# A predicated copy picks each token's own slot, one spread product serves both slots, and ScalarE applies the fourth layer norm

**Profiler page.** One profiled execution on the slowest core, in us unless ns is written; L12 is line 12 of the kernel. 1 busy time (PEld: TensorE's weight loads), 2 busy tenths in 40 slices (PEclk: granted clock), 3 DMA queues, 4 the chain that ended last, 5 costly groups with the idle time before them and its releaser, 6 DMA issues.

```text
span 277.6 us, 7763 instructions
## 1 busy us (share of the span) xinstructions
PE 228.5 (82%) x2973; PEld 165.4 (60%) x2985; DVE 189.9 (68%) x400; ACT 150.1 (54%) x380; POOL 153.0 (55%) x220
## 2 busy tenths in 40 slices
PE   0658977898989998899899998898998988768353
PEld 0426845667766876756767767565566765544222
DVE  3982846133575375825885869989897699998971
ACT  3842398463576864567548565673735635243110
POOL 8266496478159308197039369475567367454521
PEclk9999999798899999999999999999999999968975
DMA  5402200000000000000000000000000000000000
GB/s 141 134 24 57 64 2 1 2 0 2 2 2 4 0 2 4 2 2 0 2 2 4 5 0 2 4 2 1 2 12 1 2 2 12 9 13 0 9 19 9
DMA packets 7890, 3.90 MB, mean 14 GB/s; under 512 B 2230, under 2 KB 7856, under 8 KB 7856
## 3 DMA queue, kind: packets, MB, share of 16 engines
q1 hardware_dynamic: 6272, 2.63, 3.5%
q10 hardware_dynamic: 1584, 0.79, 1.0%
HBM read 2.89 MB, written 0.52 MB: 12 GB/s over the span
## 4 chain that ended last, share of the span: by engine, by line
PE 53%; DVE 19%; issue 10%; POOL 8%; ACT 7%; POOLq 0%; ACTq 0%; DVEq 0%
PE pair L303 6%; PE pair L366 5%; PE pair L392 5%; PE pair L404 5%; PE pair L380 4%; DVE shift_f L1353 3%; PE pair L458 2%; PE pair L416 2%; ACT p_sb L1002 2%; PE pair L480 2%; PE pair L328 2%; ACT px L1062 2%; POOL ln_rstd L628 2%; DVE pair L1365 2%; PE pair L243 2%
## 5 line engine op out<-in xcount | busy, mean ns | idle before, releaser
L1325 DVE TENSOR_REDUCE comb<-pair 128x8 bf16<-128x1024 f32 x32 | 37.8, 1225 | 25.8 <-PE pair L343 25.7
L1002 ACT ACTIVATE p_sb<-pair 128x1024 f32<-128x1024 f32 x32 | 31.5, 1020 | 10.7 <-PE pair L370 10.7
L710 POOL TENSOR_TENSOR q_bf<-q_sb,selT 128x512 bf16<-128x512 f32 x16 | 18.3, 1155 | 17.1 <-issue 8.6
L719 POOL TENSOR_TENSOR q_slot<-q_sb,selT 128x512 f32<-128x512 f32 x16 | 18.2, 1155 | 11.7 <-ACT selT L833 11.7
L1353 DVE TENSOR_REDUCE shift_f<-pair 128x8 f32<-128x1024 f32 x16 | 18.8, 1218 | 2.1 <-PE pair L444 2.1
L1062 ACT ACTIVATE px<-pair 128x1024 f32<-128x1024 f32 x16 | 16.2, 1023 | 6.8 <-PE pair L469 6.7
L1365 DVE TENSOR_SCALAR pair<-pair 128x1024 f32<-128x1024 f32 x16 | 19.3, 1225 | 0.5 <-PE pair L458 0.5
L366 PE MATMUL pair<-q_slot,k_sb 32*128 32x256 f32 x256 | 18.5, 401 | 1.3 <-issue 0.6
L380 PE MATMUL pair<-p_sb,v_sb 128*32 128x256 f32 x256 | 17.2, 384 | 0.7 <-ACT k_sb L833 0.4
L404 PE MATMUL pair<-w_rec,spread_rows 128*128 128x128 f32 x128 | 16.1, 279 | 0.9 <-ACT p_sb L1002 0.8
L392 PE MATMUL pair<-p_sb,den_rows 128*32 128x128 f32 x512 | 16.4, 283 | 0.0
(11 more groups left out here) (257 smaller groups left out, 611.8 us busy)
## 6 DMA issues: line engine op xcount, KB each, us to landing
out_dram<-result SPq DMA_DIRECT2D x8, 64.0 KB, 1.6
wq_load<-in_L_ffn_wq_dram ACTq DMA_DIRECT2D x1, 256.0 KB, 2.9
wk_load<-in_L_ffn_wk_dram ACTq DMA_DIRECT2D x1, 256.0 KB, 3.4
wv_sb<-in_L_ffn_wv_dram ACTq DMA_DIRECT2D x1, 256.0 KB, 4.1
wo_sb<-in_L_ffn_wo_dram SPq DMA_DIRECT2D x16, 16.0 KB
x_sb<-in_x_dram SPq DMA_DIRECT2D x1, 256.0 KB, 3.8
x_sb<-in_x_dram SPq DMA_DIRECT2D x1, 192.0 KB, 3.0
c_sb<-in_ctx_dram SPq DMA_DIRECT2D x1, 192.0 KB, 3.8
```

The costliest lines, as they stand in the source:

```text
L710: pool.tensor_tensor(q_bf[:, b % 2, slot], q_sb[:, b % 2], selT[:, b, slot, :].unsqueeze(1).to_broadcast([P, G, P]), ALU.mult).then_inc(s[ ...
L1002: act.activation(p_sb[:, 2 * gp + r].rearrange("p k a t -> p (k a t)"), pair_row[home["s", b, gp][r]], ACT.Exp).then_inc(s["exp_s"], 1)
L1325: dve.tensor_reduce(comb[:, b % 2, slot, 2 * r:2 * r + 2, :, 0].rearrange("p i g -> p (i g)"), pair[home["mx", b, slot][r]][:].rearrange(" ...
```

**Old kernel.**

| what | value |
|---|---|
| time, median of 3 runs | 280.01 us (279.73 to 280.26) |
| the profiled execution: its time, its span | 279.5 us, 277.6 us |
| TensorE busy (matmul) | 228.5 us, 82% of the span |
| VectorE busy | 189.9 us, 68% |
| GpSimd busy | 153.0 us, 55% |
| ScalarE busy | 150.1 us, 54% |
| mean granted TensorE clock | 0.954 of full speed |

**Reference program.**

```python
# layer 2: four experts, each token goes to its two best (S = 128 tokens a batch here, 16 heads of 8)
probs = softmax(x @ router_w + router_b);  top2 = top_k(probs, 2)
for e in range(4):                      # over the tokens routed to e
    q, k, v = xg @ wq[e] + bq[e], xg @ wk[e] + bk[e], xg @ wv[e] + bv[e]
    att = softmax(where(valid, q @ k.T * 0.5, -1e9))     # by head
    out[tokens] += probs[tokens, e] * ((att @ v) @ wo[e] + bo[e])
# layer 4: feed-forward on values rounded to fp4 by blocks of 16
xq = fp4(layernorm(x));  h = silu(xq @ fp4(w_gate).T) * (xq @ fp4(w_up).T);  y = fp4(h) @ fp4(w_down).T
```

**Patch.** ScalarE copies only slot 0's half of a value bank to the new tile `own`; VectorE then overwrites it with slot 1's half, read from the bank, on the rows where `selT` for slot 1 is not zero (`moe_pick`). The bank is released by that copy on VectorE, no longer by ScalarE's. `spread_rows` has its ones on the rows of both slots, so that one product a group gives the sum of both weights, in one bank. VectorE's product writes `a_sum` itself, and `moe_asum` is gone. ScalarE applies the fourth norm with a bias that GpSimd works out, and VectorE starts from the block scales. Two semaphores of the weights' setup become one. GpSimd runs `setup` ahead of `setup_late`. The lists of steps of TensorE, GpSimd, ScalarE and VectorE, and TensorE's choice of banks, are written anew throughout; of them only GpSimd's first line is shown.

```diff
-        spread_rows = sb("spread_rows", [P, 8, H, HD])
+        spread_rows = sb("spread_rows", [P, G, H, HD])
-        p_sb, pv_sb = sb("p_sb", [P, 4, 2, 2, 2 * P]), sb("pv_sb", [P, G, 2 * P])
+        p_sb, own = sb("p_sb", [P, 4, 2, 2, 2 * P]), sb("own", [P, G, P])
-        a_sb, a_sum = sb("a_sb", [P, G, 2, P]), sb("a_sum", [P, G, P])
+        a_sum = sb("a_sum", [P, G, P])
...
             def moe_values(b, gp, at):
-                ps = take("pv", (b, gp), at, (s["pv_s"], 2 * b + gp + 1))
+                ps = take("pv", (b, gp), at, (s["own_s"], 2 * b + gp + 1))
...
             def moe_spread(b, at):
                 pe.wait_ge(s["rw_s"], b + 1)
-                ps = take_pair(at, (s["a_s"], b + 1))
-                home["e", b] = at
+                ps = take("e", b, at, (s["a_s"], b + 1))
                 for g in range(G):
-                    for slot in range(2):
-                        to = (g % 2) * 2 * P + slot * P
-                        last = mm(ps[:, g // 2, to:to + P], spread_rows[:, 4 * slot + g].rearrange("p h d -> p (h d)"),
-                                  w_rec[:], start=True, stop=True)
+                    last = mm(ps[:, g * P:(g + 1) * P], spread_rows[:, g].rearrange("p h d -> p (h d)"), w_rec[:],
+                              start=True, stop=True)
...
             def moe_out(b, at):
-                pe.wait_ge(s["asum_s"], b + 1)
+                pe.wait_ge(s["a_s"], b + 1)
...
             def rstd(which, lo, hi):                                                     # GpSimd
-                if which < 4:
-                    link(last)
-                    last = pool.tensor_tensor(ln_shift[at], ln_mean[at], ln_rstd[at], ALU.mult)
+                link(last)
+                last = pool.tensor_tensor(ln_shift[at], ln_mean[at], ln_rstd[at], ALU.mult)
...
-            def moe_asum(b):                                                             # GpSimd
-                pool.tensor_tensor(a_sum[:], a_sb[:, :, 0, :], a_sb[:, :, 1, :], ALU.add).then_inc(s["asum_s"], 1)
...
-            setup_late(); setup(); front_rstd(0); front_sq(0); front_rn(0); front_rstd(1); weights_up(0)
+            setup(); setup_late(); front_rstd(0); front_sq(0); front_rn(0); front_rstd(1); weights_up(0)
...
             def moe_values(b, gp):                                                       # ScalarE
-                copy(pv_sb[:, 2 * gp:2 * gp + 2].rearrange("p g t -> p (g t)"), bank[home["pv", (b, gp)]]).then_inc(s["pv_s"], 1)
+                copy(own[:, 2 * gp:2 * gp + 2, :], bank[home["pv", (b, gp)]].rearrange("p (g w t) -> p g w t", g=2, w=2)[:, :, 0, :]
+                     ).then_inc(s["pv_s"], 1)
...
+            def tail_n4(b):                                                              # ScalarE
+                act.wait_ge(s["rstd4"], b + 1)
+                if b >= 1:
+                    act.wait_ge(s["n4q_s"], b)
+                norm_apply(n4[:], x3[:, b, :], 4, b).then_inc(s["n4_s"], 1)
...
+            def moe_pick(b, gp):                                                         # VectorE
+                dve.wait_ge(s["pv_s"], 2 * b + gp + 1)
+                dve.copy_predicated(own[:, 2 * gp:2 * gp + 2, :], selT[:, b, 1, :].bitcast(U16).unsqueeze(1).to_broadcast([P, 2, P]),
+                                    bank[home["pv", (b, gp)]].rearrange("p (g w t) -> p g w t", g=2, w=2)[:, :, 1, :]
+                                    ).then_inc(s["own_s"], 1)
+
             def moe_attended(b):
                 dve.wait_ge(s["e_ps"], b + 1)
-                dve.wait_ge(s["pv_s"], 2 * b + 2)
-                if b >= 1:
-                    dve.wait_ge(s["asum_s"], b)
-                dve.tensor_tensor(a_sb[:].rearrange("p g w t -> p (g w t)"), pair_row[home["e", b]],
-                                  pv_sb[:].rearrange("p g t -> p (g t)"), ALU.mult).then_inc(s["a_s"], 1)
+                dve.wait_ge(s["own_s"], 2 * b + 2)
+                if b >= 1:
+                    dve.wait_ge(s["y_ps"], b)
+                dve.tensor_tensor(a_sum[:].rearrange("p g t -> p (g t)"), bank[home["e", b]],
+                                  own[:].rearrange("p g t -> p (g t)"), ALU.mult).then_inc(s["a_s"], 1)
...
             def tail_n4(b):
-                dve.wait_ge(s["rstd4"], b + 1)
+                dve.wait_ge(s["n4_s"], b + 1)
                 if b >= 1:
                     dve.wait_ge(s["n4q_s"], b)
-                link(norm_apply(n4[:], x3[:, b, :], 4, b))
                 block_scales(n_absmax[:], n_scale[:], n_rec[:], n4[:].rearrange("p (b c) -> p b c", c=FB), "q4_rec")
```

More of the change, by code:

```diff
@@ L8 @@
 I32 = mybir.dt.int32
+U16 = mybir.dt.uint16
 ALU = mybir.AluOpType
@@ L308, in moe_q @@
                 if b == 0:
-                    pe.wait_ge(s["wq_s"], 1)
+                    pe.wait_ge(s["heads_s"], 1)
                     pe.wait_ge(s["split_s"], 1)
@@ L526, in _ @@
[L526 to L535, removed]
@@ new lines, in _ @@
+            moe_k(0, 7); front_rows(0, 6); front_rt(1, 4); moe_v(0, 5); front_sel(0, 6); setup_out_bias(7)
+            front_wrows(0, 6); front_cT(2, 4); cross_kv(0, 7); moe_max(0, 0, 0, 1); front_ft(2, 4); front_wsel(0, 6)
+            cross_kv(1, 7); setup_ffn(0, 6); moe_max(0, 1, 0, 1); setup_ffn(1, 6); front_n2T(1, 7); setup_ffn(2, 6)
+            front_logits(1, 7); moe_k(1, 4); front_n1T(2, 6); moe_mv(0, 7); moe_q(1, 5); front_rows(1, 4)
+            front_fv(2, 6); moe_q(2, 5); moe_scores(0, 0, 0, 1); front_dots(2, 6); front_nrm(2, 7)
@@ new lines, in _ @@
+            moe_scores(0, 1, 0, 1); front_sel(1, 6); moe_values(0, 0, 7); front_rt(2, 4); front_sel(2, 6)
+            moe_k(2, 7); front_sel(3, 6); moe_max(1, 0, 0, 1); moe_values(0, 1, 5); moe_sums(0, 6)
+            front_wrows(1, 7); moe_max(1, 1, 0, 1); moe_q(3, 4); front_wsel(1, 6); moe_spread(0, 7); moe_mv(1, 6)
+            moe_max(2, 0, 0, 1); moe_v(1, 6); moe_out(0, 7); moe_scores(1, 0, 0, 2); moe_max(2, 1, 1, 3)
+            moe_v(2, 0); moe_scores(1, 1, 1, 2); moe_values(1, 0, 6); moe_mv(2, 7); front_n2T(2, 2); cross_n3T(0, 3)
@@ new lines, in _ @@
+            moe_k(3, 0); front_logits(2, 6); moe_sums(1, 4); moe_scores(2, 0, 0, 1); moe_values(1, 1, 6)
+            moe_q(4, 7); moe_max(3, 0, 0, 2); moe_spread(1, 6); moe_values(2, 0, 7); moe_scores(2, 1, 0, 1)
+            moe_k(4, 6); cross_q(0, 7); moe_max(3, 1, 0, 2); moe_out(1, 6); cross_max(0, 0, 1); moe_sums(2, 7)
+            moe_mv(3, 6); cross_scores(0, 0, 2); moe_values(2, 1, 6); cross_n3T(1, 2); front_rows(2, 3); moe_q(5, 7)
+            cross_shifts(0, 6); moe_spread(2, 2); cross_shifted(0, 0); cross_q(1, 6); front_sel(4, 7)
@@ new lines, in _ @@
+            cross_shifted(0, 1); moe_v(3, 3); front_sel(5, 7); front_wrows(2, 2); moe_max(4, 0, 0, 2)
+            cross_values(0, 6); moe_scores(3, 0, 0, 1); front_wsel(2, 7); moe_out(2, 6); moe_max(4, 1, 0, 2)
+            moe_values(3, 0, 6); moe_v(4, 7); moe_scores(3, 1, 0, 1); moe_mv(4, 6); moe_k(5, 7); cross_max(1, 0, 2)
+            cross_kv(2, 6); moe_q(6, 7); cross_n3T(2, 6); moe_max(5, 0, 0, 1); moe_sums(3, 4); cross_shifts(1, 6)
+            moe_values(3, 1, 7); moe_scores(4, 0, 0, 1); cross_scores(1, 2, 3); moe_spread(3, 0)
@@ new lines, in _ @@
+            moe_values(4, 0, 2); cross_shifted(1, 0); cross_q(2, 3); cross_out(0, 0); cross_shifted(1, 1)
+            front_sel(6, 1); moe_out(3, 4); moe_max(5, 1, 1, 3); moe_scores(4, 1, 0, 2); moe_k(6, 2)
+            cross_values(1, 3); moe_mv(5, 6); cross_kv(3, 7); moe_sums(4, 4); moe_scores(5, 0, 0, 1)
+            cross_out(1, 6); moe_values(4, 1, 7); cross_max(2, 0, 2); moe_v(5, 6); cross_n3T(3, 0); moe_q(7, 1)
+            moe_scores(5, 1, 1, 3); cross_scores(2, 0, 2); cross_shifts(2, 2); moe_spread(4, 3); cross_q(3, 6)
@@ new lines, in _ @@
+            cross_shifted(2, 0); moe_values(5, 0, 7); cross_shifted(2, 1); moe_max(6, 0, 0, 1); moe_sums(5, 6)
+            cross_values(2, 7); moe_max(6, 1, 0, 1); moe_out(4, 6); moe_k(7, 7); cross_max(3, 0, 2); front_sel(7, 6)
+            moe_values(5, 1, 2); moe_mv(6, 7); cross_kv(4, 6); tail_n4T(0, 3); cross_n3T(4, 0); cross_out(2, 1)
+            moe_v(6, 4); cross_scores(3, 0, 1); cross_shifts(3, 6); cross_q(4, 7); tail_gate(0, 2)
+            cross_shifted(3, 0); moe_spread(5, 6); moe_v(7, 7); cross_shifted(3, 1); moe_scores(6, 0, 0, 2)
@@ new lines, in _ @@
+            moe_max(7, 0, 1, 3); cross_values(3, 0); moe_scores(6, 1, 1, 2); moe_out(5, 6); moe_max(7, 1, 0, 1)
+            moe_values(6, 0, 6); moe_sums(6, 7); moe_mv(7, 4); cross_max(4, 0, 1); moe_values(6, 1, 6)
+            cross_kv(5, 7); cross_n3T(5, 4); cross_out(3, 5); tail_n4T(1, 0); tail_hiddenT(0, 7)
+            moe_scores(7, 0, 0, 2); tail_gate(1, 1); cross_shifts(4, 6); cross_q(5, 7); moe_spread(6, 0)
+            tail_n4T(2, 4); tail_down(0, 5); moe_scores(7, 1, 1, 3); cross_scores(4, 0, 2); moe_out(6, 2)
@@ new lines, in _ @@
+            tail_gate(2, 3); moe_sums(7, 2); tail_hiddenT(1, 3); moe_values(7, 0, 6); cross_shifted(4, 0)
```

(87 more changed lines are left out.)

159 lines of the change are left out of this document (27 added, 132 removed).

**Predicted.** TensorE was taken to bound the kernel where the change acts. About 7.4 us of the halved product's saving, less 0.9 us for the last 40 us, gave 6.5 us: from 280.0 to 273.5 us, range 267.5 to 279.5 us.

**Effect.** The kernel now needs 3.2% less time.

The changed kernel took 270.94 us (median of 4 runs, 269.15 to 272.28) against 279.87 us before: a ratio of 0.9677, with a 95% interval of 0.9607 to 0.9747. That is 8.9 us faster. The profiled execution took 272.02 us, with a span of 270.3 us. Executions that took over 1.5% more than the fastest of the same kernel are left out of all times and ratios here: one of four with the product issued twice, two of six with the norm and the setup back.

A forecast was written before the change was run, and what follows sets the result against it.

The forecast's parts named there:

- TensorE sheds 8.0 us of product, of which 6.5 reach the end: Spread product (L404): matmuls halve from 16.1 to about 8.0 us; 7.4 us leave TensorE-bound stages, less 0.9 for the last 40 us.
- The rewritten lists count as zero: Rewritten orders of the engines' steps: could gain or lose some us, counted as zero and left to the range.
- The strongest way to be slower: Value banks free only after VectorE's copy: 16 TensorE waits of 0.7 us cost 11 us, giving 284.5; slower overall had chance 0.13.
- GpSimd's slot sum is off the chain and brings nothing to the sum: Between weights product and output projection: GpSimd loses 10.2 us of sums (L736), 1.28 us latency per batch, off the chain.
- VectorE ends 1.5 us lighter: VectorE's balance: 16 predicated copies add 6.7 us; halving L1343 gives back about 4.3 us, the moved norm 3.9 us.
- The norm and the setup have no term in the sum: Norm moving to ScalarE counted only as 3.9 us off VectorE; the GpSimd setup order was not mentioned.

**Why the time fell, and which steps of the prediction held.**

The prediction was 273.5 us with a range of 267.5 to 279.5 us, and the time was 270.9 us, so direction and range held. That the total came out near the forecast is in part luck: about half of the gain came from parts that had no term in the sum, the term for TensorE's work was too large, and the rewritten lists, taken as zero, were not.

The main cause of the 8.9 us is two parts of about the same size. The first is the slot part (the pick, the single spread product, no slot sum) in lists written for it: with the fourth norm back on VectorE and the old order of GpSimd's setup, and all else as in the change, the kernel took 275.5 us, 4.2 us less than the kernel before that ran beside it. The second is that norm and setup, which bring the time from 275.5 to 270.9 us: 4.5 us. In the first part the lists and banks matter as much as the work: the same slot part put by hand into the old lists took 283.3 us, 7.8 us more than in the new ones. Less work for TensorE, which is busy 38.2 of 40 us in the middle, is the part of that work whose worth was measured: with the spread product issued twice in the changed kernel it took 276.2 us, so the halving is worth 5.2 us there. The new lists with the old work (and without the choice of the own slot) took 289.4 us. So neither the slot part as it was changed nor the new lists were a gain alone, and the single values do not add up to 8.9 us. Each difference within the new lists is known to about 3 us, an estimate from the spread of a few runs.

Step by step:

- *TensorE sheds 8.0 us of product, of which 6.5 reach the end.* The product fell by 7.1 us (16.1 to 9.0). Of these, 5.2 us reached the end in the new lists and 3.0 us in the old ones, where the halved product alone took 276.4 us. The step held in kind, and its size was too large.
- *The rewritten lists count as zero.* This step failed. For the slot part with banks freed by VectorE's copy they are worth 7.8 us (283.3 to 275.5 us) and decide the sign. Most of that can be had in the old lists too: there the slot part took 277.1 us once ScalarE's copy freed the banks. So a likely reading is that the new lists gain mainly by an earlier release of the banks; the places in the old lists were chosen by hand, and no run separates the order of steps from the choice of banks.
- *The strongest way to be slower: value banks held until VectorE's copy, 16 waits of 0.7 us, 11 us in all, 284.5 us.* It did not happen in the changed kernel, whose TensorE waits have no row for the picked tile. It did happen in the old lists: TensorE's waits for that tile come to 11.0 us in the execution that was traced, the kernel took 283.3 us, and with the banks freed earlier 6.2 us less. The mechanism was right there; that the sums agree so closely is chance, as there were nine waits, of up to 2.3 us.
- *GpSimd's slot sum is off the chain and brings nothing to the sum.* A step of nearly that size put back on GpSimd in the new lists, at a place chosen by hand, took the kernel to 278.9 us, 7.9 us more. That is what the new lists would pay, and not what the old kernel paid: there TensorE's waits have no row for the slot sum, and one of the eight sums (1.27 us) stands on the chain that ended last. In the old lists the slot part with early banks, without a slot sum, took 277.1 us, no better than the halved product with the sum (276.4 us). Since the former also has the picks on VectorE, what the sum cost by itself is not shown.
- *VectorE ends 1.5 us lighter.* This failed: it got 6.0 us busier (189.9 to 195.9). The pieces were sized well: the pick takes 440 ns (0.42 us estimated, from a line drawn on below the two widths that gave it), the halved product 683 ns for 1221, and 3.9 us of norm left; that is 1.2 us less. The other 7.2 us are other operations that became longer. Some of them show it in the trace, where they overlap GpSimd: rounding steps of 0.23 us take 0.83 to 0.98 us.
- *The norm and the setup have no term in the sum.* The norm was counted in VectorE's balance alone, the setup nowhere. They are worth 4.5 us together. Of the setup the trace shows the way. TensorE's first transpose of the context waited 6.7 us for GpSimd's padding before and 4.1 us for the context's load after, and the first transpose of the normalised input starts at 8.44 us for 9.52 us. These are the rows of TensorE's waits, before and after:

```profile
PE pair L213 <- POOL c_sb L642: 6.7, 1, 6.7
```

```profile
PE pair L214 <- DMA c_sb<-in_ctx_dram: 4.1, 1, 4.1
```

Not all of the gain in the middle arrives. The expert layer ends 13.5 us earlier and the kernel 7.3 us earlier in the two traces. Behind it VectorE is the fullest engine (34.7 of 40 us between 220 and 260 us, 35.5 before), which is a possible reason, as is TensorE's lower granted clock there (0.79 for 0.91); no run tried either. What stays open besides: how the 4.5 us split between norm and setup, and what the choice of banks does apart from the order of steps; neither was tried alone.

**What to carry to other kernels.**

Where every engine runs a fixed list, a removed operation is worth what the lists let through: here the same slot part took 283.3 us in one set of lists and 275.5 us in another, and 7 us of matmuls less gave 3.0 to 5.2 us. When the release of a PSUM bank moves to a busy engine, look for that release among TensorE's waits; if it is there, free the bank with an idle engine's copy, or write the lists anew so that no wait for it is left. Price a new list only together with the work it was written for: these took 289.4 us with the old work and 270.9 us with the new.

**What the runs showed of the hardware.**

In these traces some of VectorE's operations on SBUF took about three to four times as long beside GpSimd's. In the setup after, the two casts of 128x512 take 1.22 and 1.31 us while GpSimd fills `spread_rows`; before, they took 0.43 and 0.42 us, the first of them beside a one-column power on GpSimd. VectorE's lines of the timeline before, then GpSimd's:

```profile
7.25 0.43 DVE L1165 CAST bias_block<-bias_col 128x512 bf16<-128x512 f32 x1
7.59 0.42 DVE L1166 CAST shift_rows<-shift_col 128x512 bf16<-128x512 f32 x1
```

```profile
6.88 0.84 POOL L628 TENSOR_TENSOR ln_rstd<-ln_var,neg_half 128x1 f32<-128x1 f32 x1
```

The same after:

```profile
3.69 1.22 DVE L1163 CAST bias_block<-bias_col 128x512 bf16<-128x512 f32 x1
4.83 1.31 DVE L1164 CAST shift_rows<-shift_col 128x512 bf16<-128x512 f32 x1
```

```profile
3.54 1.09 POOL L649 TENSOR_SCALAR_AFFINE_SELECT spread_rows<-spread_rows 128x512 f32<-128x512 f32 x1
...
4.77 1.08 POOL L651 TENSOR_SCALAR_AFFINE_SELECT spread_rows<-spread_rows 128x512 f32<-128x512 f32 x1
```

Each cast ends 0.28 or 0.29 us after the GpSimd step that overlaps it has ended (4.63 and 5.85 us). The rounding steps late in the kernel do the same: one that took 0.22 us at 235.11 us starts again, for another batch, at 242.56 us, takes 0.98 us and ends at 243.54 us, just behind GpSimd's addition of 242.54 to 243.47 us.

```profile
235.11 0.22 DVE L1226 TENSOR_SCALAR n_e<-n_v 128x128 int32<-128x128 int32 x1
...
242.56 0.98 DVE L1226 TENSOR_SCALAR n_e<-n_v 128x128 int32<-128x128 int32 x1
```

```profile
242.54 0.93 POOL L791 TENSOR_TENSOR h_v<-h_v,h_e 128x352 f32<-128x352 f32 x1
```

The Trainium skill, page "SBUF — State Buffer", section "Who interferes with whom", says that copies, casts and operations with a scalar on VectorE can take a pair of ports that GpSimd uses too, and that whoever comes second then waits for the other's whole instruction. The trace agrees for these pairs: the casts grow by 0.79 and 0.89 us. It does not for the cast before, which started at 7.25 us within GpSimd's one-column power (6.88 to 7.72 us) and was not held up. So the earlier setup has a price in VectorE's busy time, and operations on GpSimd are not free for VectorE, even where nothing waits for them. What of this reaches the end no run shows.
